# Four PSUM banks for gate and up, x transposed by DMA, one quantized stripe moved, the last token tile in halves

**Trace summary.** How to read it: one execution, slowest core, us unless ns; L and a number is a source line. 1 busy time by engine, 2 the same in 40 slices (tenths; PEclk the granted TensorE clock), 3 DMA queues, 4 the chain that set the end, 5 groups by cost and what they waited for, 6 DMA issues and landing times.

```text
span 905.0 us, 10964 instructions
## 1 busy us (share of the span) xinstructions
PE 862.5 (95%) x3984; PEld 409.3 (45%) x3984; DVE 581.1 (64%) x854; ACT 489.5 (54%) x614; POOL 380.3 (42%) x219
## 2 busy tenths in 40 slices
PE   7999999879999989999999999979899999999996
PEld 4556444334444434444455544424344444444442
DVE  1477968989989978998847767767721411321155
ACT  4778788657886778578624445777620322023110
POOL 0554546656576756485660103757520221022000
PEclk9999999999999999999999999989999999999998
DMA  9950812314132132411500000322110111000111
GB/s 346 416 243 1 318 31 57 69 36 104 43 88 56 64 91 67 114 33 38 129 1 1 1 1 15 65 56 56 33 32 1 24 24 47 0 1 1 47 49 45
DMA packets 83717, 64.29 MB, mean 71 GB/s; under 512 B 75216, under 2 KB 75984, under 8 KB 80848
## 3 DMA queue, kind: packets, MB, share of 16 engines
q1 hardware_dynamic: 83088, 62.56, 23.5%
q10 hardware_dynamic: 576, 1.05, 0.4%
HBM read 41.31 MB, written 4.19 MB: 50 GB/s over the span
## 4 chain that ended last, share of the span: by engine, by line
PE 62%; DVE 17%; issue 5%; ACT 5%; DVEq 5%; POOL 4%; DMA 1%; SPq 1%; ACTq 0%; POOLq 0%
PE bank L1027 13%; PE bank L1020 13%; PE bank L1110 13%; DVE big L1310 6%; PE bank L1084 5%; PE bank L903 5%; DVEq L1311 4%; PE bank L936 3%; DVE sring L1298 3%; PE bank L915 3%; PE bank L978 3%; PE bank L955 3%; POOL attn L568 2%; PE bank L947 1%; ACT x_nat L661 1%
## 5 line engine op out<-in xcount | busy, mean ns | idle before, releaser
L1027 PE MATMUL bank<-x_reg,big 128*128 128x512 f16 x1040 | 248.0, 386 | 13.5 <-ACT sring L723 13.5
L1020 PE MATMUL bank<-x_reg,big 128*128 128x512 f16 x1040 | 242.6, 380 | 9.4 <-DVE sring L1298 9.4
L1027 PEld LDWEIGHTS bank<-x_reg,big 128*128 128x128 fp8e4 (+1 forms) x1040 | 102.2, 99 | 142.3 <-ACT sring L723 19.5
L1298 DVE SCALAR_TENSOR_TENSOR sring<-bank,u_sc,sring 128x512 f32<-128x512 f32 x108 | 80.2, 742 | 133.0 <-PE bank L1027 100.9
L1020 PEld LDWEIGHTS bank<-x_reg,big 128*128 128x128 fp8e4 (+1 forms) x1040 | 101.3, 98 | 136.6 <-DVE sring L1298 11.1
L541 POOL TENSOR_TENSOR attn<-sring,attn 128x512 f16<-128x512 f32 x64 | 114.1, 1783 | 113.0 <-ACT attn L733 109.2
L1084 PE MATMUL bank<-big,attn 128*128 128x512 fp8e4 x512 | 121.0, 379 | 3.5 <-DVE x_reg L1386 3.1
L723 ACT ACTIVATE sring<-bank,g_sc 128x512 f32<-128x512 f32 x108 | 73.1, 677 | 89.5 <-PE bank L1020 89.4
L604 POOL TENSOR_TENSOR attn<-sring,attn 128x512 f16<-128x512 f32 x24 | 34.9, 1453 | 144.6 <-ACT attn L751 144.6
L1310 DVE TENSOR_TENSOR big<-big,attn 128x1408 f32<-128x1408 f32 x42 | 89.3, 2126 | 0.8
L568 POOL TENSOR_SCALAR attn<-big 128x1408 uint8<-128x1408 f32 x36 | 72.8, 2021 | 22.1 <-ACT attn L710 12.5
(11 more groups left out here) (144 smaller groups left out, 1051.9 us busy)
## 6 DMA issues: line engine op xcount, KB each, us to landing
big<-w_in SPq DMA_DIRECT2D x24, 704.0 KB, 4.4
big<-gate_T_in SPq DMA_DIRECT2D x4, 1024.0 KB, 11.9
big<-up_T_in SPq DMA_DIRECT2D x4, 1024.0 KB, 21.6
x_nat<-x_nat_in SPq DMA_DIRECT2D x4, 1024.0 KB, 21.9
big<-down_T_in SPq DMA_DIRECT2D x4, 1024.0 KB, 19.5
x_reg<-x_T_in SPq DMA_DIRECT2D x3, 1024.0 KB, 19.8
out<-x_nat SPq DMA_DIRECT2D x3, 1024.0 KB, 3.9
x_reg<-x_T_in ACTq DMA_DIRECT2D x4, 256.0 KB, 6.0
```

The source lines that it names most:

```text
L1020: m = pe.matmul(gate_ps(n)[:, :], w, x, start=(i == 0), stop=(i == len(ops[0]) - 1))
L1027: m = pe.matmul(up_ps(n)[:, :], w, x, start=(i == 0), stop=(i == len(ops[1]) - 1))
L1298: STT(out=sring[:, n % 2, :], in0=up_ps(n)[:, :], scalar=sc, in1=sring[:, n % 2, :], op0=ALU.mult, op1=ALU.mult).then_inc(f.h, 1)
```

**Old kernel.**

- time, median of 3 (lowest, highest): 908.27 us (906.72, 908.28)
- the profiled execution: 906.81 us, span 905.0 us
- TensorE busy: 862.5 us (95%)
- VectorE, ScalarE, GpSimd busy: 581.1, 489.5, 380.3 us
- chain that ended last, PE's share: 62%
- granted clock, mean: 0.99

**Reference program.**

```python
x = L0_attn_x                                     # (4, 512, 512) f32
x = layernorm(x + attn(x, Wqkv0, bqkv0, Wo0, bo0))  # one head, d = 128
x = layernorm(x + ffn0(x, gate_w, up_w, down_w))    # hidden 2048, weights to {-1, 0, 1} by a threshold
x = layernorm(x + attn(x, Wqkv1, bqkv1, Wo1, bo1))
x = layernorm(x + ffn1(x, w1, w2, w3))              # hidden 1376, weights to 16 NF4 levels in blocks of 64

def nf4_quant_dequant(w):
    flat = w.reshape(-1, 64)
    absmax = max(abs(flat), axis=1)
    idx = searchsorted(bounds, flat / absmax)
    return (NF4_CODE[idx] * absmax).reshape(w.shape)
# both FFNs: down(silu(gate(x)) * up(x))
```

**Change tried.**

- Gate and up take turns in four banks, and gate waits for the silu two tiles back, up for the product two tiles back. The small products use a Y bank instead.
- x 0, x 7 and x 8 are transposed by DMA like the others, from staging places of four tiles in `big`; the PE transposes and their copies go.
- Eight stripes are quantized in the first FFN, one in the second attention (two steps a batch), three in the second FFN as before. The steps of the first FFN end at tile 59.
- The last token tile's down product is made in two halves of 256 columns, in two banks, with statistics by half; the inverse root of the last layernorm has seven small operations in place of ten.
- Some small products, scales and normalizations are moved to other tiles; four normalizations at tile 8 of the second FFN move to tiles 18 to 21.

```diff
+STRIPES = {0: 8, 3: 1, 1: 3}
+BASE = {0: 0, 3: NQ * 8, 1: NQ * 9}
+LAST_STEP = 59
+ONE_STEP = [n for n in range(3, LAST_STEP + 1) if n % NT0]
+TWO_STEPS = [9, 12] + [NT0 * b + j for b in (1, 2) for j in (8, 10, 12)] + [NT0 * 3 + j for j in (8, 10)]
+CUM = {0: [sum(i <= n for i in ONE_STEP + TWO_STEPS) for n in range(N0)],
+       3: [NQ * 8 + n + 1 for n in range(2 * B)],
+       1: [NQ * 9 + min(NQ * 3, max(0, NQ * 3 * (n - 3) // 13)) for n in range(N1)]}
...
-X_AT = [(0, 3, 1), (0, 9, 2), (0, 20, 3), (0, 27, 4), (0, 43, 5), (0, 58, 6), (1, 3, 9), (1, 8, 10), (1, 23, 11)]
+X_AT = [(2, 0, 0), (0, 3, 1), (0, 9, 2), (0, 20, 3), (0, 27, 4), (0, 43, 5), (0, 58, 6), (3, 0, 7), (3, TT, 8),
+        (1, 3, 9), (1, 8, 10), (1, 23, 11)]
...
-            reg, at = (x_reg, 2048) if e >= TT * X_NUM[11] else (w_reg, 1536)
-            at += 512 * (e % 2)
+            i = X_AT[e // TT][2]
+            if i in (0, 7, 8):
+                reg, at = big, 512 * (e % TT) + (10240 if i == 0 else 0)
+            else:
+                reg, at = (x_reg, 2048) if i == 11 else (w_reg, 1536)
+                at += 512 * (e % 2)
...
-            return X[(2 * n) % 3]
+            return X[(2 * n) % 4]
 
         def up_ps(n):
-            return X[(2 * n + 1) % 3]
+            return X[(2 * n + 1) % 4]
+        def last_ps(h):
+            return (Y[TT - 1], gate_ps(N1 - 1))[h][:, 0:256]
...
+            for t in range(TT):
+                transposes(2, t + 1)
...
+            for t in range(2 * TT):
+                transposes(3, t + 1)
+            next_stripe(3, None)
...
-            def x_hi(a, b):
-                for kt in range(KT):
-                    act.wait_ge(a.xt_mm, 4 * b + kt + 1)
-                    act.activation(xh[b][:, kt, :], X[XT[kt]][:, :], ACT.Copy, scale=XSCALE).then_inc(a.xhi, 1)
...
+                    if i == 0:
+                        act.wait_ge(a_tern, 6)
+                    elif i in (7, 8):
+                        wait_xt(act, X_NUM[i] - 1)
...
-            x_hi(at[0], 0)
+            for t in range(TT):
+                upper(2, t)
...
+                heights(steps_at(3, 2 * b))
                 if b + 1 < B:
                     q_evac(1, b + 1)
                 if b in (1, 2):
                     normalize(6 + b, (b + 2) % B, range(TT))
+                elif b == 0:
+                    heights(steps_at(3, 1))
                 pt_copy(1, b)
-                if b == 1:
-                    for kt in range(KT):
-                        act.wait_ge(fx_mm, kt + 1)
-                        act.activation(xh[B - 1][:, kt, :], X[XT[kt]][:, :], ACT.Copy, scale=XSCALE).then_inc(fx_hi, 1)
-                if b == 2:
-                    x_hi(at[1], 0)
+                if b in (1, 2):
+                    for t in range(TT):
+                        upper(3, TT * (b - 1) + t)
                 if b == 3:
                     act.wait_ge(v_g1, 1)
                     silu(1, 0)
                 o_evac(1, b)
+                if b:
+                    heights(steps_at(3, 2 * b + 1))
...
-            def transpose_x(b, kt, ps, done):
-                for t in range(TT):
-                    m = pe.transpose(ps[:, t * P:(t + 1) * P], x_nat[:, (b * TT + t) * H + kt * P:(b * TT + t) * H + (kt + 1) * P],
-                                     idf[:, :])
-                m.then_inc(done, 1)
-            def x_transposes(b, number, done, ready):
-                pe.wait_ge(ln, 4 * (number + 1))
-                for kt in range(KT):
-                    pe.wait_ge(*ready[kt])
-                    transpose_x(b, kt, X[XT[kt]], done)
...
-                if n == 0:
-                    pe.wait_ge(a.xlo, 4)
-                elif j == 0:
+                if j == 0:
                     wait_xt(pe, X_NUM[8 * l + b])
...
-                if n == 0:
-                    pe.wait_ge(a.exp, 4 * (B - 1) + 1)
-                elif n == 1:
-                    pe.wait_ge(a.exp, 4 * (B - 1) + 3)
+                if n < 2:
+                    pe.wait_ge(a.exp, 4 * (B - 1) + 2 * n + 1)
                 else:
-                    pe.wait_ge(f.h, n - 1)
+                    pe.wait_ge(f.silu, n - 1)
                 for i, (w, x) in enumerate(ops[0]):
                     m = pe.matmul(gate_ps(n)[:, :], w, x, start=(i == 0), stop=(i == len(ops[0]) - 1))
                 m.then_inc(f.g_mm, 1)
-                if n == 0:
-                    pe.wait_ge(a.exp, 4 * (B - 1) + 2)
+                if n < 2:
+                    pe.wait_ge(a.exp, 4 * (B - 1) + 2 * n + 2)
                 else:
-                    pe.wait_ge(f.silu, n)
+                    pe.wait_ge(f.h, n - 1)
...
-                        x_transposes(B - 1, 7, fx_mm, ((a.exp, 8), (a.v_sb, 3), (a.q_sb, 3), (a.k_sb, 3)))
-                    if b == 2:
-                        x_transposes(0, 8 * l, a.xt_mm, ((a.exp, 12), (a.v_sb, 4), (a.q_sb, 4), (a.k_sb, 4)))
...
+            def down1_halves():
+                f, b, t = ff[1], B - 1, TT - 1
+                pe.wait_ge(f.y_rd, 4 * (b - 1) + t + 1)
+                pe.wait_ge(f.silu, N1)
+                for h in range(2):
+                    for j in range(NT1):
+                        rows = P if j < NT1 - 1 else LASTROWS
+                        for part, (hp, wp) in enumerate(down1_ops(b, j)):
+                            m = pe.matmul(last_ps(h), hp[0:rows, t * P:(t + 1) * P], wp[0:rows, j, h * 256:h * 256 + 256],
...
-            def x_lo(a, b):
-                for kt in range(KT):
-                    dve.wait_ge(a.xhi, 4 * b + kt + 1)
-                    STT(out=xl[b][:, kt, :], in0=X[XT[kt]][:, :], scalar=XSCALE, in1=xh[b][:, kt, :], op0=ALU.mult,
-                        op1=ALU.subtract).then_inc(a.xlo, 1)
...
+                    steps(steps_at(3, 2 * b - 1))
...
+                    steps(steps_at(3, 2 * b))
...
+                if b in (1, 2):
+                    for t in range(TT):
+                        lower(3, TT * (b - 1) + t)
...
+            def root(t):
+                var, y, z, _ = (nv[:, 1, k, t:t + 1] for k in range(4))
+                TS(var, mv[:, 1, t, 1:2], EPS, None, ALU.add)
+                dve.drain()
+                TS(y.bitcast(I32), var.bitcast(I32), -0.5, ROOT_BITS, ALU.mult, ALU.add)
+                dve.drain()
+                STT(out=z, in0=y, scalar=var, in1=y, op0=ALU.mult, op1=ALU.mult)
+                dve.drain()
+                STT(out=z, in0=z, scalar=-10.0 / 3.0 * ROOT_0 ** 2, in1=z, op0=ALU.add, op1=ALU.mult)
+                dve.drain()
+                STT(out=y, in0=z, scalar=5.0 * ROOT_0 ** 4, in1=y, op0=ALU.add, op1=ALU.mult)
+                dve.drain()
+                STT(out=z, in0=y, scalar=var, in1=y, op0=ALU.mult, op1=ALU.mult)
+                dve.drain()
+                STT(out=y, in0=z, scalar=-3.0 * ROOT_1 ** 2, in1=y, op0=ALU.add, op1=ALU.mult)
+                dve.drain()
+            def last_apply(t, h):
+                x = x_tile(B - 1, t) if h is None else x_tile(B - 1, t)[:, 256 * h:256 * h + 256]
+                TS(x, x, mv[:, 1, t, 0:1], nv[:, 1, 1, t:t + 1], ALU.subtract, ALU.mult).then_inc(ln_last, 1)
             def last_layernorm(t):
                 ln_stats(15, B - 1, (t,))
-                rsqrt(15, slice(t, t + 1))
-                dve.drain()
-                x = x_tile(B - 1, t)
-                TS(x, x, nv[:, 1, 1, t:t + 1], nv[:, 1, 3, t:t + 1], ALU.mult, ALU.add).then_inc(ln_last, 1)
+                root(t)
+                last_apply(t, None)
+            def last_half(h):
+                dve.wait_ge(ff[1].d_mm, 4 * B + h)
+                y, sc = ytmp[:, 256 * h:256 * h + 256], sc_bc[:, 256 * h:256 * h + 256]
+                TTo(y, last_ps(h), sc, ALU.mult).then_inc(ff[1].y_rd, 1)
+                dve.drain()
+                x = x_tile(B - 1, TT - 1)[:, 256 * h:256 * h + 256]
+                x_rp = x.rearrange("q (p r) -> q r p", r=2)
+                TTo(x_rp, x_rp, y.rearrange("q (r p) -> q r p", r=2), ALU.add)
+                dve.drain()
+                dve.bn_stats(last_stats[:, h, :], x)
...
+            for h in range(2):
+                last_half(h)
+            dve.bn_aggr(mv[:, 1, TT - 1, :], last_stats[:, :, :])
+            dve.drain()
+            root(TT - 1)
+            for h in range(2):
+                last_apply(TT - 1, h)
```

More of the change, by code:

```diff
@@ L1 @@
 from contextlib import ExitStack
+import math
 import numpy as np
@@ L56 @@
 BIG = 2.0 ** 60
+ROOT_1 = 0.5 ** (1.0 / 3.0)
+ROOT_0 = (0.375 * ROOT_1) ** 0.2
+ROOT_BITS = float(0x5F3759DF + round(math.log2(ROOT_0) * 2 ** 23) - 2 ** 31)
 ONE = 8
@@ new lines @@
+BASE = {0: 0, 3: NQ * 8, 1: NQ * 9}
[5 more added lines that the diff above has]
+       1: [NQ * 9 + min(NQ * 3, max(0, NQ * 3 * (n - 3) // 13)) for n in range(N1)]}
+assert all(CUM[p][-1] == BASE[p] + NQ * STRIPES[p] for p in STRIPES)
@@ L88, in steps_at @@
 def steps_at(phase, n):
-    cum, before = ((CUM0, 0), (CUM1, NQ * STRIPES0))[phase]
-    return range(cum[n - 1] if n else before, cum[n])
```

(123 more changed lines are left out.)

52 lines of the change are left out of this document (14 added, 38 removed).

**Predicted.** TensorE bounds the kernel, busy 862 of 905 us; 908.3 - 15 (bank waits) - 3 (clock) - 5 (PE transposes) + 3 (new waits, moved stripe) - 2 (end) = 886 us, 8 times in 10 between 872 and 900.

**Outcome.** New time over old: 1.0134, so slower.

The changed kernel takes 920.02 us (median of 4, 918.39 to 920.54) against 907.74 us (906.72 to 908.28): a ratio of 1.0134, 95% interval 1.0116 to 1.0151. It is 12.3 us slower, where 886 us was forecast.

The account below looks back on a forecast made before the run.

Parts of the forecast that it names:

- Transposes: Three blocks of PE transposes of x, 1.75 us each, leave TensorE's path: 5 us saved, 1 or 2 us of new waits.
- 10 us of room: x is needed some 10 us after the exponentials that precede it, while the replacing DMA lands in about 2.5 us.
- Four banks: Gate and up reads get one more half tile of slack; 15 of 26 us of gate, up and down waits won.
- The second FFN would wait less: At its start 75 us hold 12.3 us of idle TensorE, which four banks were to reduce; part of the 15 us.
- Eight VectorE steps less in the first FFN: Steps of about 2.1 us leave the first FFN, some 17 us off its busiest engine.
- 3 us from the clock: A TensorE that waits less should keep its granted clock, which falls to 0.93 early in the second FFN: 3 us saved.
- The moved stripe: Its steps fall on VectorE between PSUM reads in the second attention, where TensorE never waited: 2 us charged.
- The end: Behind the last matmul 8.1 us pass; halves and a shorter root should save about 2 us.
- The way to a slower kernel: Little of the 26 us returns and eight moved steps delay attention reads, 16 us in all: near 917 us; slower: 0.04.
- a ring that holds the FFNs: The two-place ring behind the banks, not the banks, limits both FFNs, so little of the 26 us comes back.

**Why the prediction was wrong.**

The forecast was 886 us, a gain of 22; the change cost 12.3 us. The main cause is the transposes of x 0, x 7 and x 8: moved to DMA, they are eight issues in a row on one queue at 1.3 us each, and TensorE waits for the last of them. In a stand-in for the change (922.1 us, transposes made as plain copies that hold the queue as long), putting these three back on TensorE alone gave 911.0 us, 11.1 us less. The second cause is the packing of the w3 block maxima onto the tiles with doubled quantizing steps: spreading them alone gave 915.4 us, 6.7 us less. Both together gave 904.8 us, beside 907.1 us for the kernel before in the same stand-in, where the change cost 15.0 us. The two account for the whole loss.

- **Transposes: 5 us saved, at most 1 or 2 us of new waits.** This is the step that failed in the sign. The forecast took the 2.5 us from issue to landing of one transpose and compared it with 10 us of room. The eight of one batch are issued one after the other: 10.36 us on the queue in the changed kernel's trace, and the landing behind it. From the first issue to the first product that can read x pass 11.7 us, and the room from there to the moment when TensorE needs x 7 was 8.9 us, not 10. The waits were 2.6, 2.75 and 4.68 us, 10.0 in all, for 5.25 us of TensorE's work saved; behind the longest one the granted clock of the next product was 0.54, and it took 5.02 us instead of 2.75. These add up to 7 us; putting the three back gave 11.1, and what the rest is stays open. With the train made twice as long (20.42 us) the wait for x 7 grew by 10.05 us; with 5.78 us it vanished, and the first attention was 1.7 us shorter than in the kernel before: the saving was right, the price was not. The trace of the kernel before had the price: two transposes held the queue for 2.50 us.
- **Four banks: 15 of the 26 us of waits won.** A term mis-sized by an order. With both causes of the loss removed, four banks took 904.8 us and three 906.6: 1.8 us. With both causes left in, the stand-in took 922.1 us with either. In the changed kernel's trace the waits for gate, up and down were 28.8 us. A bank more lets TensorE run half a tile further ahead; why that won so little is read from the waits, which moved to other places (25.6 us with three banks and 22.7 with four, both causes removed): a tile is late because VectorE, ScalarE or GpSimd has other work in its turn.
- **The second FFN would wait less.** It takes 370.3 us before and after, and its 24 quantizing steps were not touched. TensorE waited 13.2 us for its gate and up banks there before and 13.1 after. From 605 to 665 us of the changed kernel's span VectorE and ScalarE are busy 48.0 and 46.3 of 60 us and TensorE 47.0; that the chain of the steps sets this pace is read from the trace's chain, and no run took the steps away.
- **Eight VectorE steps less in the first FFN.** VectorE did get 6.7 us freer in the stretch from 200 to 300 us, and TensorE waited 2.8 us less there. The forecast read the total of a stage and not where the change put the rest: the first FFN as a whole got 5.5 us longer. With no spare bank, the two small products that find row maxima wait for a down bank between batches, and VectorE reads them at tiles 18 and 34 instead of 21 and 28. The weights of the second attention are scaled after that, and the loads of w3 that use their place start at tile 38 instead of 35. What follows was put onto tiles 41 to 47; the run with the maxima spread up to tile 53 shows that it need not have been.
- **3 us from the clock.** Nothing in the sum: its mean was 0.99 and is 0.989. It rose where the forecast looked, from 0.95 to 1.00 between 560 and 660 us of the span, and fell at new waits: to 0.54 in the first product of the second FFN, and from 0.98 to 0.95 between 300 and 400 us. In the stand-in with x transposed by TensorE the second FFN took 368.0 us, where the kernel before took 369.9 in the same stand-in, with 13.1 and 13.9 us of waits for those banks; that the rest is the clock's is likely, and no run isolates it.
- **The moved stripe: 2 us.** About right. With x transposed by TensorE in both, the second attention takes 83.5 us in the stand-in with the stripe and 80.7 in the kernel before, 2.8 us, which is the stripe's price unless another edit of the change saved time there. TensorE's waits in it say the same: 1.0 us more for VectorE, and a new one of 1.7 us for ScalarE's normalization.
- **The end: 2 us.** Right in kind, 1.2 us measured (8.1 to 6.9 us behind the last matmul).
- **The way to a slower kernel** named the moved steps, at 16 us, with a ring that holds the FFNs. The banks were indeed worth little, but the steps cost some 2.8 us and the trains of transposes were not named.

A second issuing queue would be the obvious remedy for the train, and none was tried. The Trainium skill, page "DMA: Bandwidth & Descriptors", section "Silent corruption: two transposing streams in flight at once", says that two such streams must not be in flight together, as both outputs can be corrupted without a sign; no run here shows it.

**What to carry to other kernels.**

A DMA that replaces compute has two prices: its landing, and its place in the issuing queue; for a batch that is needed at once, count the issues, multiply, add what the last still takes to land, and compare with the room before the first reader. Spread over tiles (two transposes for each 5.2 us tile) the same transposes were free here. When a change moves work between tiles, add up each engine's turn tile by tile at the new places, and ask of a bigger buffer whether the producer or consumer behind it is late on average or only once.

**What the runs showed of the hardware.**

Plain copies of 128 x 128 fp16 within SBUF held the issuing queue 0.64 us each (32 in 20.42 us), and of 128 x 512 fp16 0.72 us (8 in 5.78 us), while a transpose of 128 x 512 fp16 took 1.3 us (8 in 10.36 us). Copies of 128 x 256 took 0.66 us (16 in 10.61 us): cutting a copy costs nearly in proportion to the pieces.

VectorE's additions got longer while GpSimd worked beside them. The same four additions of 128 x 512 in the second attention, in the timeline of the kernel before:

```profile
470.36 2.49 DVE L1391 TENSOR_TENSOR x_nat<-x_nat,x_reg 128x512 f32<-128x512 f32 x4
```

and of the changed kernel, where a step of the moved stripe runs on GpSimd at that moment:

```profile
477.04 3.65 DVE L1407 TENSOR_TENSOR x_nat<-x_nat,x_reg 128x512 f32<-128x512 f32 x4
477.12 1.82 POOL L593 TENSOR_SCALAR big<-big 128x1408 uint8<-128x1408 f32 x1
```

TensorE then waits 2.56 us for VectorE's copy behind them, 1.40 us before. That GpSimd is what slows them is borne out by a pair of runs. In the stand-in with both edits and four banks the additions lie beside the same step and take 3.47 us, and TensorE waits 2.38 us; with three banks the step ends 0.1 us after they begin:

```profile
469.89 1.37 POOL L599 TENSOR_SCALAR big<-big 128x1408 uint8<-128x1408 f32 x1
471.16 2.48 DVE L1443 TENSOR_TENSOR x_nat<-x_nat,x_reg 128x512 f32<-128x512 f32 x4
```

They take 2.48 us again, TensorE waits 1.40 us, and the second attention is 1.0 us shorter (82.5 against 83.5 us). So about 1 us of the moved stripe's 2.8 us is this overlap: a matter of where its step falls, not of how long it is.
